# A six-block transformer kernel: groups without a barrier, and a new order of its chains' steps

### Which function is being tuned?

```python
x = x + L0_xattn(norm(x), ctx, ctx)   # 16 heads, strided keys of the context
x = x + L0_attn(norm(x))              # scores from distances of 3-d positions, causal
x = x + L0_ffn(norm(x))               # shared expert and the best 2 of 8 experts, width 512
x = x + L1_xattn(norm(x), ctx)        # causal self attention, cross attention, ffn of 1024, 3 norms
x = x + L1_attn(norm(x))              # differential attention over 16 heads, ffn of 1024
x = x + L1_ffn(norm(x))               # product keys: top 16 of 64 twice, top 16 of the pairs,
                                      # gelu and softmax weights, rows of W_up
```

### What does the change do?

All groups stand in one block, with one clearing of semaphores and one barrier at the end. Semaphores therefore count on from group to group: each wait adds the earlier groups' share. The buffers of x become three, taken by g modulo 3. Waits are written out for what the barrier had covered: the loads of the front's context wait for the last expert block of the group before, the loads of the back's context for the last output of the group before, and the norm "n0" for the read of `veA` by "y0". Writing `xnB` waits for the stores of the group before's output (before, for those of the block before the last). `PERIOD` replaces `ORDER`: in one period the front steps are those of group k and the back steps those of group k-1, save the first twelve back steps, which are the last twelve of group k-2. Five front steps stand among these twelve. The rest of the string differs from the old one, too.

```diff
-ORDER = (
-    "bbbfbbfbfbbfbbfbfbfbfbfbfbfbffbfbfbbfbbffbfbffbfbbfbbfbffbfbbbfbbbffbfbbbffbbffbbbffbbbffffbbbbf"
-    "bfbffbbbffbfbbsffsfsbfsssbbssbsbfsssbbsfsfsbbsbbbsbssfsfsbbbbbfbffffbbbfbbbbbbbbbbbbbbbbfbbb"
+PERIOD = (
+    "fffbbbbfbbbbfbbbbfbbbbbbbfbfbbbfbbbbfbfbffbfbfbfbbbffbfbffbfbffbbbfbfbfbbfbfbbfbffbfbbfbbbfbfbbf"
+    "fbbbbfffbbfbfbbfbfbfbbbffbbsfsbfsbsbfsssbssbfssfsbfsbfsssbssbfbbbbsfsfsbbbbbffbffbbfbbbbfbbbbf"
 )
-def order(streams):
-
-    return [s for s in ORDER if s in streams]
+LEAD = 12
+def order():
+    for k in range(G + 2):
+        b = 0
+        for s in PERIOD:
+            g = k if s == "f" else k - 1
+            if s == "b":
+                g -= b < LEAD
+                b += 1
+            if 0 <= g < G:
+                yield s, g
...
-        x_even = tiles("xA")
+        xs3 = [tiles("x%d" % i) for i in range(3)]
...
+        def follow(chains):
+            made = {}
+            for s, g in order():
+                if (s, g) not in made:
+                    made[s, g] = chains(g)["fbs".index(s)]()
+                next(made[s, g])
...
+                    xA = xB = xs3[g % 3]
...
+                        for t in range(T):
+                            sp.dma_start(xA[:, t, :], dram["x"][rows, t * D:(t + 1) * D]).then_inc(x_in[t], 16)
+                        if g:
+                            sp.wait_ge(pe_done, PE1["down", NBLK - 1])
                         context(0)
                         context(1)
...
+                        if g:
+                            sp.wait_ge(vec_done, V1["x6", T - 1])
+                        else:
+                            sp.wait_ge(pe_done, PE["cmat", KT - 1])
                         context(0)
                         context(1)
                         rows_of(0)
                         rows_of(1)
...
-                                pe.wait_ge(ctxA_in[t % 2], 16 * (t // 2 + 1))
+                                pe.wait_ge(ctxA_in[t % 2], 16 * (g * HALF + t // 2 + 1))
...
+                        if tag == "n0" and g:
+                            v.wait_ge(pool_done, O1["y0", "rstd"])
...
-                        if g >= 2:
-                            v.wait_ge(out_done, 16 * T * (g - 1))
+                        if g:
+                            v.wait_ge(out_done, 16 * T * g)
+                        v.wait_ge(pool_done, O["y0", "rstd"])
                         vv.scalar_tensor_tensor(mrB, mvY[:, :, 0], -1.0, rstdY, ALU.mult, ALU.mult)...
...
-            if "f" in streams:
-                nc.gpsimd.dma_reset(range(sent.num, got.num + 1))
-            nc.gpsimd.sem_clear(range(first, last + 1))
-            nc.all_engine_barrier()
-
-        group(0, "f")
-        for g in range(1, G):
-            group(g, "fbs")
-        group(G, "bs")
+        nc.gpsimd.dma_reset(range(sent.num, got.num + 1))
+        nc.gpsimd.sem_clear(range(first, last + 1))
+        nc.all_engine_barrier()
```

More of the change, by code:

```diff
@@ L54 @@
 BIG = 4096.0
+LOADS = [len([n for n in range(NBLK + 1) if n % 3 == i]) for i in range(3)]
+BLOCKS = [len([b for b in range(NBLK) if b % 2 == i]) for i in range(2)]
 class Steps:
@@ L70, in __getitem__, with __init__, step, n @@
         return self.marks.get(name if isinstance(name, tuple) else (name,), 1)
+class Of:
+    def __init__(self, steps, g):
+        self.steps, self.g = steps, g
+    def step(self, *name):
+        return self.steps.step(*((self.g,) + name if name else ()))
+    def __getitem__(self, name):
+        return self.steps[(self.g,) + (name if isinstance(name, tuple) else (name,))]
+    @property
+    def n(self):
+        return self.steps.n
 EARLY = ("wq0", "wk0", "wv0", "wo0", "bq0", "bk0", "bv0", "wo1", "bv1", "lqk", "ident", "headmask")
@@ L87, in load_layout @@
             ("earlier", P), ("ones", P), ("steps", T), ("blknum", NBLK), ("diag4", 4)]
-ORDER = (
-    "bbbfbbfbfbbfbbfbfbfbfbfbfbfbffbfbfbbfbbffbfbffbfbbfbbfbffbfbbbfbbbffbfbbbffbbffbbbffbbbffffbbbbf"
-    "bfbffbbbffbfbbsffsfsbfsssbbssbsbfsssbbsfsfsbbsbbbsbssfsfsbbbbbfbffffbbbfbbbbbbbbbbbbbbbbfbbb"
-)
-def order(streams):
-    return [s for s in ORDER if s in streams]
+PERIOD = (
+    "fffbbbbfbbbbfbbbbfbbbbbbbfbfbbbfbbbbfbfbffbfbfbfbbbffbfbffbfbffbbbfbfbfbbfbfbbfbffbfbbfbbbfbfbbf"
+    "fbbbfffbbfbfbbfbfbfbbbffbbsfsbfsbsbfsssbssbfssfsbsfbsssbssbfbbbbsfsfsbbbbbffbffbbfbbbbfbbbbf"
+)
+LEAD = 12
[9 more added lines that the diff above has]
+                yield s, g
 def build(nc, marks, dram):
@@ L148, in build @@
         down2 = sb("down2", (HID // P) * D)
-        x_odd, xnB = tiles("xB"), tiles("xnB")
+        xnB = tiles("xnB")
         aTB = sb("aTB", KT * 512).rearrange("p (k n) -> p k n", k=KT)
@@ L321, in span, with names_of, wait_scaled_of @@
             return slice(tt[0], tt[-1] + 1)
[L323 to L331, removed]
+        counts = [Steps(marks.setdefault(e, {})) for e in "pvao"]
+        def names_of(g):
+            return [Of(c, g) for c in counts]
+        def follow(chains):
[4 more added lines that the diff above has]
+                next(made[s, g])
+        def wait_scaled_of(V, A):
             def wait_scaled(e, tag, t):
@@ L338, in wait_scaled, with _, chains @@
                     e.wait_ge(act_done, A[tag, t])
-            with nc.Block() as block:
-                @block.sync
-                def _(sp):
+            return wait_scaled
+        with nc.Block() as block:
+            @block.sync
+            def _(sp):
+                def chains(g):
+                    PE, V, A, O = names_of(g)
+                    PE1, V1, A1, O1 = names_of(g - 1)
+                    wait_scaled = wait_scaled_of(V, A)
+                    xA = xB = xs3[g % 3]
                     rows = bass.ds(g * P, P)
-                    if "f" in streams:
-                        for t in range(T):
-                            sp.dma_start(xA[:, t, :], dram["x"][rows, t * D:(t + 1) * D]).then_inc(x_in[t], 16)
                     def front():
@@ L377, in block_out @@
                             sp.dma_start(ys[b * P:(b + 1) * P, :], yb[:, b % 2, :]).then_inc(yb_out[b % 2], 16)
+                        for t in range(T):
+                            sp.dma_start(xA[:, t, :], dram["x"][rows, t * D:(t + 1) * D]).then_inc(x_in[t], 16)
+                        if g:
+                            sp.wait_ge(pe_done, PE1["down", NBLK - 1])
                         context(0)
                         context(1)
-                        if streams == "f":
+                        if g == 0:
                             late_weights()
@@ L400, in front @@
                         yield
-                        sp.wait_ge(sent, 16 * T * NPICK)
+                        sp.wait_ge(sent, 16 * T * NPICK * (g + 1))
                         block_rows(0)
@@ L422, in back @@
                     def back():
-                        grows = bass.ds((g - 1) * P, P)
+                        grows = bass.ds(g * P, P)
                         def context(t):
@@ L436, in back @@
                         rows_of(1)
-                        sp.dma_start(ctxL[0:BT], dram["ctxL"][bass.ds((g - 1) * BT, BT), :].rearrange(
+                        sp.dma_start(ctxL[0:BT], dram["ctxL"][bass.ds(g * BT, BT), :].rearrange(
                             "p (t d) -> p t d", t=T)).then_inc(ctxl_in, 16)
@@ L456, in relay_in @@
                         def relay_in(t):
-                            sp.wait_ge(qk_out[t], 16)
+                            sp.wait_ge(qk_out[t], 16 * (g + 1))
                             for c, cols, landed in ((1, k_cols, k_in[t]), (0, sbuf[:, 0:1024], q_in)):
@@ L486, in side, with _, chains @@
                             yield
[L488 to L493, removed]
+                    return front, back, side
+                follow(chains)
+                sp.wait_ge(out_done, 16 * T * G)
+            @block.gpsimd
+            def _(pool):
+                def chains(g):
+                    PE, V, A, O = names_of(g)
+                    PE1, V1, A1, O1 = names_of(g - 1)
+                    wait_scaled = wait_scaled_of(V, A)
+                    xA = xB = xs3[g % 3]
                     def add(tag, t, out, a, b):
@@ L546, in front @@
                             yield
-                        pool.wait_ge(yb_out[0], 16 * ((NBLK + 1) // 2))
-                        pool.wait_ge(yb_out[1], 16 * (NBLK // 2))
+                        pool.wait_ge(yb_out[0], 16 * ((NBLK + 1) // 2) * (g + 1))
+                        pool.wait_ge(yb_out[1], 16 * (NBLK // 2) * (g + 1))
                         for t in range(T):
@@ L683, in side, with _, chains @@
                         yield
-                    run(front(), back(), side())
-                @block.tensor
-                def _(pe):
+                    return front, back, side
+                follow(chains)
+            @block.tensor
+            def _(pe):
+                def chains(g):
+                    PE, V, A, O = names_of(g)
+                    PE1, V1, A1, O1 = names_of(g - 1)
```

(56 more changed lines are left out.)

### What does the profiler show before the change?

One profiled execution on the slowest core, in us unless ns is written; L12 is line 12 of the kernel. 1 busy time (PEld: TensorE's weight loads), 2 busy tenths in 40 slices (PEclk: granted clock), 3 DMA queues, 4 the chain that ended last, 5 costly groups with the idle time before them and its releaser, 6 DMA issues. The chain is left out here.

```text
span 3171.4 us, 47836 instructions
## 1 busy us (share of the span) xinstructions
PE 2484.6 (78%) x16640; PEld 1847.6 (58%) x16640; DVE 1834.5 (58%) x7158; ACT 871.2 (27%) x1947; POOL 903.9 (29%) x1124
## 2 busy tenths in 40 slices
PE   5796899768895889958997698958899589976644
PEld 3584568545774558735685457745587356853432
DVE  2413556755658548574567556585575755674457
ACT  1212232223422233222422224222242224222211
POOL 0102124322234223241143222431332412433052
PEclk8797999879997899968998789978999699996767
DMA  6175136240642326241362405524253323623100
GB/s 238 37 279 193 67 114 225 67 164 27 201 161 101 133 83 210 95 149 60 119 220 67 164 27 180 183 77 157 75 195 115 133 79 117 222 67 110 27 0 7
DMA packets 215071, 392.33 MB, mean 124 GB/s; under 512 B 83728, under 2 KB 167952, under 8 KB 189616
## 3 DMA queue, kind: packets, MB, share of 16 engines
q1 hardware_dynamic: 208688, 372.49, 34.3%
q0 software_dynamic: 6144, 16.79, 1.6%
HBM read 350.55 MB, written 38.67 MB: 123 GB/s over the span
## 5 line engine op out<-in xcount | busy, mean ns | idle before, releaser
L916 PE MATMUL ps<-xbT,stream 128*128 128x128 f32 x2560 | 314.1, 276 | 4.1 <-DMA stream<-in_experts 3.3
L916 PEld LDWEIGHTS ps<-xbT,stream 128*128 128x128 f32 x2560 | 303.3, 192 | 17.8 <-DMA stream<-in_experts 9.2
L303 POOL TENSOR_TENSOR hTB<-pb,sbuf 128x2048 f32<-128x2048 f32 x32 | 152.3, 4774 | 379.8 <-DVE pb L1937 379.8
L500 POOL TENSOR_TENSOR rstdB<-veB,mhalf 128x2 f32<-128x2 f32 (+1 forms) x112 | 82.0, 732 | 606.5 <-DVE veB L1519 606.5
L500 POOL TENSOR_TENSOR rstdA<-veA,mhalf 128x3 f32<-128x3 f32 (+1 forms) x32 | 23.2, 725 | 614.8 <-DVE veA L1519 614.8
L1141 PE MATMUL ps<-ident,work 128*50 128x128 f32 x32 | 12.0, 376 | 197.5 <-POOL work L663 176.6
L929 PE MATMUL ps<-stream,hTA 128*128 128x256 f32 x640 | 152.5, 381 | 12.0 <-issue 7.6
L916 PE MATMUL ps<-xbT,ctxA 128*128 128x128 f32 x1280 | 157.7, 276 | 2.2 <-DMA ctxA<-in_experts 2.1
L916 PEld LDWEIGHTS ps<-xbT,ctxA 128*128 128x128 f32 x1280 | 151.4, 192 | 11.8 <-DMA ctxA<-in_experts 5.9
L1329 ACT COPY yb<-ps 128x256 f32<-128x256 f32 x120 | 44.3, 369 | 380.1 <-PE ps L929 380.1
L1165 PE MATMUL ps<-aTB,w1a 128*128 128x256 f32 x512 | 126.6, 391 | 19.3 <-ACT work L1451 17.6
(11 more groups left out here) (315 smaller groups left out, 5774.0 us busy)
## 6 DMA issues: line engine op xcount, KB each, us to landing
stream<-in_experts SPq DMA_DIRECT2D x88, 1024.0 KB, 5.2
stream<-in_experts SPq DMA_DIRECT2D x88, 512.0 KB, 6.0
ctxA<-in_experts SPq DMA_DIRECT2D x40, 1024.0 KB
work<-in_ctxT SPq DMA_DIRECT2D x32, 1028.0 KB, 7.1
hTB<-in_ctxN SPq DMA_DIRECT2D x32, 1024.0 KB, 7.7
down<-in_experts SPq DMA_DIRECT2D x40, 512.0 KB
ctxA<-in_ctxT SPq DMA_DIRECT2D x16, 1024.0 KB, 9.4
stream<-in_ctxT SPq DMA_DIRECT2D x16, 1024.0 KB, 11.7
```

Of the source, the lines that this page charges most:

```text
L303: return e.tensor_tensor(out.rearrange("p (a d h) -> p a d h", a=8, d=16), a.unsqueeze(2).broadcast_to([P, 8, 16, 16]), vals[:, t, :].rear ...
L500: nc.gpsimd.tensor_tensor(out[:, span(tag, p)], ve[:, span(tag, p)], mhalf[:, 0:len(PARTS[tag][p])], ALU.pow).then_inc(pool_done, O.step(t ...
L916: ins = mm(ps[:, 2 * (b % 2) + u, f * P:(f + 1) * P], wu[:, u, k, f * P:(f + 1) * P], xbT[:, b % 2, k, :], start=k == 0, stop=k == KT - 1)
```

### What were the times without the change?

| what | value |
|---|---|
| time, median of 3 runs | 3193.64 us (3188.27 to 3194.11) |
| profiled execution, span | 3171.4 us |
| TensorE (PE) busy | 2484.6 us, 78% of the span |
| VectorE (DVE) busy | 1834.5 us, 58% |
| ScalarE (ACT) busy | 871.2 us, 27% |
| GpSimd (POOL) busy | 903.9 us, 29% |
| DMA | 392.33 MB, mean 124 GB/s |
| loads of x of two groups, first and last start | 281.1 us and 2506.4 us (groups 1 and 7) |

### What was expected?

VectorE was taken to bound a group's end, TensorE the kernel elsewhere. 13.1 us gained less costs gave 10 us a boundary; seven boundaries made 70 us: 3193.6 - 70 = 3124 us, 8 times in 10 between 3065 and 3182 us.

### Faster or slower?

Run time went up by 3.3%.

The changed kernel takes 3289.18 us (median of 4 runs, 3286.15 to 3290.41), the kernel before 3190.95 us (4 runs, 3169.47 to 3194.11). The ratio is 1.033, 95% interval 1.030 to 1.037: slower by 3.3%, where 2.2% faster was forecast.

The account below looks back on a forecast made before the run.

Parts of the forecast that it names:

- 70 us won: Whole kernel: 10 us saved at each of seven boundaries that start a front chain (groups 1 to 7).
- Where the change acts: End of a group: VectorE bounds it, busy 25.84 of 27 us, TensorE only 4.88 us at granted clock 0.50.
- The barrier costs 3.08 us: Boundary between groups: VectorE stands 3.08 us at the barrier, which the change removes.
- the new wait for the output store: Boundary without barrier: waiting for the last output store may give back most of the barrier's 3.08 us.
- 10 us a boundary: Each group boundary: 13.1 us gained, less about 3 us and the new store wait, taken as 10 us net.
- The 10.0 us of matmuls moved: Next group's first-tile query projection, keys and values (3.60, 1.94, 4.50 us of TensorE) move into the VectorE-bound end.
- The front's eviction and masking: VectorE-bound group end: these steps, 1.60 and 1.23 us, lengthen a stretch where VectorE is full, about 3 us.
- The middle has the same work in another order: Middle of a group: no price from rows, so no size given; widens the range both ways.
- The rival named: Waiting front steps hold up the back chain's end, middle loses more: 5 us a boundary, about 3207 us; slower 0.09.

### Why was the prediction wrong?

**The main cause.** The new order of the steps loses the time; the missing barrier doesn't. With the old order, no barrier and the x loads issued ahead of the context's, the kernel took 3153.6 us, 0.8% less than before. With six front steps of the next group moved ahead of the next back chain's first step, five of them among the last twelve back steps of the group before (the lead), and the old order behind them, it took 3238.6 us: 85 us more. The new order of the group's middle on top of it, which is the changed kernel, made 3289.2 us: another 51 us. (By the ratios to the kernel before, taken on the same chips, the lead is 2.9% and the middle 1.2%, which is 93 and 38 us; the spans of the profiled executions say 81 and 49 us. The sizes are as sure as these three agree.) The 98 us against the kernel before are these two less what the structure saves, where the forecast had 70 us won. The split between the two holds in this order only. The new middle put on the old order without the lead, and with the x loads behind the context's, took 3340.7 us, 130 us over the old order with the same late loads. Less the 57 to 63 us that these loads cost, an estimate for it is about 3280 us, close to the changed kernel. So the lead costs 85 us on the old middle and little on the new one, and the two losses in part stand for each other. Without the lead too, the front's last step stood ahead of the last twelve back steps there, which accounts for some 40 us of it.

**The lead.** A back chain ends with four output sums on VectorE, one for each tile, and the next one begins with y0, the first instruction of its norm. Against the old order without a barrier and with x loaded first, the lead made the seam from the second output sum to y0 grow from 18.1 to 41.4 us, and the stage behind it gave back 13.6 us. The first back chain also starts 27 us later, once, at 307.5 for 280.5 us. The 23.3 us of the seam have four parts and a rest of 0.4 us, read from the distances between landmarks as steps were put in one after the other:
- 4.6 us: the front chain's last step (the sum of the experts' rows) has to stand ahead of the back chain's last twelve steps. Before, VectorE did it while GpSimd and TensorE prepared the last output sum; now it waits there (4.87 us) and pays for the sum elsewhere. Moved alone, with no lead, it made the kernel take 3192.7 us for 3153.6: 39 us in all (47 us by the ratios, 36 us by the spans).
- 3.3 us: the norm's three steps and the query projection, on a VectorE that was full, net of 0.6 us saved at the fourth sum. They gave back 1.5 us behind the seam. With these four steps as the whole lead the kernel took 3222.0 us.
- 7.3 us: keys and values of the first tile, ahead of the back chain's last transpose in TensorE's queue; the transpose ran 5 us after its input was ready.
- 7.7 us: keys and values of the second tile, ahead of y0 on both engines. With this step moved behind y0 in the changed kernel this gap went from 11.7 to 2.6 us, and the time didn't fall (3298.1 us): the work came back behind y0.

**The low clock.** In the kernel before, the last 34 us up to the next back chain's start have TensorE at a granted clock of 0.50, the lower of the two levels, with 4.88 us of matmuls in them. In the changed kernel the same end of the chain holds 27.9 us of matmuls, and 18.5 us of these ran at 0.50. Summed over slices of 5 us, TensorE's busy time times its granted clock is 2302 us before and 2308 us after, the same work. Busy time lost to the low clock, by the same estimate of busy time times (1 - clock), went from 182 to 254 us, idle time from 687 to 723 us. So 72 of the 113 us between the spans are matmuls at the lower clock. The runs in between tell which steps pay in which way. From the old order with x first to the front's last step moved alone, idle time rose from 676 to 707 us and the clock's part from 172 to 182 us. With the lead of four steps they are 707 and 183 us. With the keys and values of two tiles added to it, idle time stays at 708 us and the clock's part is 218 us. (These are single executions, and that of the four-step lead is 13 us shorter than its median.) So the last step costs mainly waits, and the keys and values cost mainly matmuls at the low clock. Whether they would still be a loss at the full clock, no run shows. The Trainium skill says of the lower level ("TensorE: Matmul & The Clock Gate", Part 1): "the default state is throttled, and activity releases the throttle". The traces agree, with 0.50 at the back chain's end and 0.96 to 1.00 in the dense stages.

**The middle.** From the first feed-forward to the product with the values it takes 124.9 us for 117.5. The new order puts expert steps of the front ahead of back steps on which a chain of short waits depends. The products of queries and keys (the scores) end in sums on VectorE, and the chain goes on with a transpose of these sums on TensorE. In the changed kernel VectorE's last partial sum for the attention's totals

```profile
1648.59 1.47 DVE L1989 TENSOR_REDUCE pT<-hTB 128x16 f32<-128x512 f32 x2
```

ends at 1650.06 us, and TensorE, busy with expert matmuls, turns to it 2.9 us later:

```profile
1651.26 1.89 PE L985 MATMUL ps<-stream,hTA 128*128 128x256 f32 x8
1652.99 0.27 PE L1156 MATMUL ps<-ident,pT 128*128 128x128 f32 x1
```

In the kernel before, TensorE starts the same transpose 0.06 us after that sum's end:

```profile
1589.27 1.46 DVE L1918 TENSOR_REDUCE pT<-hTB 128x16 f32<-128x512 f32 x2
...
1590.79 0.33 PE L1100 MATMUL ps<-ident,pT 128*128 128x128 f32 x1 [0.16 <-DVE pT L1918]
```

All six periods show 2.9 us after and 0.06 us before. The rest of the 7.4 us, 4.7 us, had been lost by the time the scores began; its largest piece is the stretch from the first to the last projection to queries, keys and values, 20.0 us for 16.2. With the new order only up to the scores and the old one behind, this distance stayed at 124.5 us and the kernel took 3313.6 us, so the loss lies in the first half. Which of its steps make it was not tried one by one.

**Point by point.**
- Where the change acts, TensorE has little to do and VectorE bounds it: right (30.7 of 36 us before).
- The barrier costs 3.08 us, and the new wait for the output store may give most of it back: right; with the old order, no barrier and x loaded first, y0 came 2.3 us after the last output sum, for 3.5 us before, and VectorE waited about 2 us for the store. But the sum of 10 us a boundary kept the 3.08 us whole; by the prediction's own terms it would have been near 7 us.
- The 10.0 us of matmuls moved are saved behind the seam: right in kind and too small. The change moves 22.9 us of matmuls and not 10.0, the second tile's keys and values with them, and it gave back 16.3 us there.
- The front's eviction and masking lengthen the full stretch by about 3 us, and so one boundary nets 10 us: this is the step that failed. The stretch grew by 23.6 us in the changed kernel. Only the eviction and the masking of one tile were counted. Not counted were the norm's steps, the second tile, the front's last step that a lead drives from its hidden place, the matmuls at the low clock, and that every engine takes its steps in order, so that the back chain waits for the front's. The sum also had no term for the first back chain, which starts 23 us later.
- The middle has the same work in another order and can't be priced from rows; it widens the range both ways: it cost 38 to 51 us, all on one side. The rival named, front steps that hold up the back chain's end and a loss in the middle, is what happened. It was priced at 5 us a boundary less the barrier's 3.08, where the traces show 14.7 us net a period.

### What carries over to other kernels?

A stretch in which one engine is full and another idle is free room only for work that needs nothing of the full one and that nobody behind it in the idle one's queue is waiting for; count every step moved there on both engines, and take matmul times at the clock of that stretch, not of the one they come from. Before steps of the next round are moved ahead, see what the last steps of this round are hidden behind: here the front's last step lost its place, and that alone cost about 40 us. Take a barrier away and reorder in two changes, and when a barrier goes, look at which small load now queues behind large ones.

### What did the runs show of the hardware?

Four loads of 128 KB issued behind 4 MB on the same queue landed 10.7 us after their issue, and 2.6 us when issued first; VectorE stood 11.31 us for them. The Trainium skill states the ordering this rests on ("DMA: Bandwidth & Descriptors", Two DMAs through the same engine are not ordered): within one queue of an engine, descriptors start in order, though they are pipelined. The late landing agrees with it.

How long a matmul takes follows the clock granted while it runs, and not the mean of the stage. The same eight matmuls of the query projection took 3.60 us at a granted clock of 1.00 behind the barrier and 5.43 us at 0.68 at the end of the back chain. A set of 32 value matmuls took 4.50 us at 0.84 before (first tile), and 3.84 us at 1.00 (first tile) and 6.34 us at 0.58 (second tile) after. A clearing of semaphores and a barrier of all engines held VectorE 3.08 us; counting the semaphores on over all groups cost nothing that shows, in a kernel that was 0.8% faster (3153.6 us) without the barriers and with its old order.
